# Last attention layer of a four-layer graph kernel, done in one pass over the edges; the per-node output pass moved to earlier layers

## The edit

- The dense node pass leaves `a3`. Its first part (x plus the constant row) is made in `cb`: a load and a store of 512 KB per chunk, two 128x512 products, two constant rows and a copy on ScalarE. Its second part (the root product, plus that sum) is made in `rb`: two loads and a store of 512 KB, eight products, one activation and one VectorE addition of 128 x 1024 per chunk.
- `a3`, `s3` and `w3` become one block, `layer3`: VectorE keeps a running maximum, weighs and sums the rows of a chunk (`total`) between the variance and the normalisation of the next chunk, and GpSimd scatters chunk c and then gathers chunk c + 3. The rows h and the table `fin` no longer pass through memory; a state of 66 floats per edge is stored instead.
- `carry_state` takes the place of the last `carry`; `skewed` is used with a lag of 0; a few small index steps move in `edge_structure`.

```diff
                             sp.dma_start(edge_cols(idx_last, c), ptr[c.k][:, :]).then_inc(x_out[c.k], 16)
+                        else:
+
+                            free(sp, n_made, c)
+                            sp.dma_start(nx[c.k][0:parts(c), :].rearrange("p (t d) -> p t d", d=D),
+                                         nodes_of(A["x"], c)).then_inc(nx_in[c.k], 16)
...
                     def late(c):
                         ready(sp, s_ready, c)
                         sp.dma_start(edge_cols(result, c), (s if first else y)[c.k][:, :, :]).then_inc(s_out[c.k], 16)
+                        if not first:
+                            ready(sp, ny_ready, c)
+                            sp.dma_start(nodes_of(x_kept, c), ny[c.k][0:parts(c), :, :]).then_inc(ny_out[c.k], 16)
...
+                        if not first:
+                            ready(act, n_made, c)
+                            free(act, ny_out, c, 16)
+                            nc.scalar.activation(ny[c.k][:, :, :], o_ps[c.k][:, :].rearrange("p (t d) -> p t d", d=D),
+                                                 ACT.Copy).then_inc(ny_ready[c.k], 1)
...
+                        if not first:
+
+                            ready(pe, nx_in, c, 16)
+                            free(pe, ny_ready, c)
+                            for half in range(2):
+                                part = slice(half * T * D, (half + 1) * T * D)
+                                nc.tensor.matmul(o_ps[c.k][:, part], ident[:, :], nx[c.k][:, part],
+                                                 start=True, stop=False, skip_group_check=True)
+                                last = add_row(o_ps[c.k][:, part], ADD_INACTIVE)
+                            last.then_inc(n_made[c.k], 1)
...
+                        if not first:
+
+                            free(sp, nht_ready, c)
+                            sp.dma_start(nz[c.k][:, :], z_nodes[bass.ds(c.index, 1)]
+                                         .rearrange("o p n -> (o p) n")).then_inc(nz_in[c.k], 16)
+                            if isinstance(c.half, int) and c.half == 0:
+                                keep(c)
...
                         ready(sp, s_ready, c)
                         sp.dma_start(edge_cols(rows(result), c), y[c.k][:, :, :]).then_inc(s_out[c.k], 16)
+                        if not first:
+                            ready(sp, ny_ready, c)
+                            sp.dma_start(nodes_of(out, c), ny[c.k][0:parts(c), :, :]).then_inc(ny_out[c.k], 16)
+                            if not (isinstance(c.index, int) and c.index + 2 >= CH):
+
+                                keep(at(c.half + 1, c.k))
+
+                    def keep(c):
+                        sp.dma_start(nx[c.k][0:parts(c), :].rearrange("p (t d) -> p t d", d=D),
+                                     nodes_of(x_kept, c)).then_inc(nx_in[c.k], 16)
...
+                            ready(act, nz_in, c, 16)
+                            free(act, n_made, c)
+                            nc.scalar.activation(nht[c.k][:, :], nz[c.k][:, :], ACT.Relu, bias=bn_col[:, 1:2],
+                                                 scale=bn_col[:, 0:1]).then_inc(nht_ready[c.k], 1)
...
+                        if not first and not (isinstance(c.index, int) and c.index == 0):
+                            inactive(prev(c))
+
+                    def inactive(c):
+
+                        ready(pe, nht_ready, c)
+                        ready_prev(pe, ny_ready, c)
+                        for j in range(TN // 2):
+                            last = nc.tensor.matmul(o_ps[:, j * P:(j + 1) * P], nht[c.k][:, j * P:(j + 1) * P],
+                                                    wblock[:, ROOT2, :], start=True, stop=True)
+                        last.then_inc(n_made[c.k], 1)
...
+                        if not first:
+                            ready(dve, n_made, c)
+                            ready(dve, nx_in, c, 16)
+                            free(dve, ny_out, c, 16)
+                            dve.tensor_tensor(ny[c.k][:, :, :].rearrange("p t d -> p (t d)"), o_ps[:, :],
+                                              nx[c.k][:, :], ALU.add).then_inc(ny_ready[c.k], 1)
...
+
+                    def put(c):
+                        take_rows(pool, to, out_all, to_in, scattered, c, behind_cols)
+                        ready(pool, y_ready, c)
+                        pool.sem_inc(begun, 1)
+                        for t in range(T):
+                            scatter_valid(pool, out, to[c.k][:, t:t + 1], y[c.k][:, t, :]).then_inc(scattered[c.k], 16)
+                    following(pool, CH, get, put)
+                    for k in range(2):
+                        pool.wait_ge(scattered[k], 16 * T * (CH // 2 + (1 - k)))
...
+                    def step_on(c, nxt):
+                        if c is not None:
+                            turn_out(c)
+                        if nxt is not None:
+                            squares(act, xc[nxt.k][:, :, :], sq[nxt.k][:, :, :], centred, squared, nxt)
+                        if c is not None:
+                            ready(act, argued, c)
+                            nc.scalar.activation(power[c.k][:, :, :], power[c.k][:, :, :],
+                                                 ACT.Exp).then_inc(weighed[c.k], 1)
+                        if nxt is not None:
+                            deviation(act, var[nxt.k][:, :], sd[nxt.k][:, :], summed, rooted, nxt)
+                    passing(act, CH, step_on)
...
+                    def grade(c):
+
+                        ready(dve, tanhed, c)
+                        v = m[c.k][:, :, :]
+                        st.mark(dve.tensor_scalar(stop[:, :], cur[c.k][:, SAME_NEXT, :], 1.0, HUGE,
+                                                  ALU.subtract, ALU.mult))
+                        st.mark(dve.tensor_copy(high[c.k][:, T:T + 1], high[1 - c.k][:, 0:1]))
+                        st.link(dve.tensor_tensor(v, v, rb(W_OUT, T), ALU.mult))
+                        st.link(dve.reduce_sum(score[:, :], v, AX.X))
+                        dve.sem_inc(m_used[c.k], 1)
+                        st.link(dve.tensor_tensor_scan(high[c.k][:, T - 1::-1], stop[:, ::-1], score[:, ::-1],
+                                                       high[c.k][:, T:T + 1], ALU.add, ALU.max))
+                        st.mark(dve.tensor_tensor(power[c.k][:, 1, :], high[c.k][:, 1:T + 1], stop[:, :], ALU.add))
+                        st.link(dve.tensor_tensor(power[c.k][:, 0, :], score[:, :], high[c.k][:, 0:T], ALU.subtract))
+                        st.link(dve.tensor_tensor(power[c.k][:, 1, :], power[c.k][:, 1, :], high[c.k][:, 0:T],
+                                                  ALU.subtract))
+                        dve.sem_inc(argued[c.k], 1)
+
                     def back(c):
                         variance(dve, sq[c.k][:, :, :], var[c.k][:, :], squared, summed, c)
+                        if not (isinstance(c.index, int) and c.index == 0):
+                            total(prev(c))
                         ready(dve, rooted, c)
                         st.link(dve.reciprocal(mean[c.k][:, :], sd[c.k][:, :]))
                         free(dve, h_turned, c)
-                        free(dve, h_out, c, 16)
                         for a in range(2):
                             st.mark(dve.scalar_tensor_tensor(h[c.k][:, :, a, :], xc[c.k][:, a * T:(a + 1) * T, :], 0.0,
                                                              bc(mean[c.k][:, a * T:(a + 1) * T], T), ALU.max, ALU.mult))
                         st.wait()
                         dve.sem_inc(h_ready[c.k], 1)
...
+                    def total(c):
+
+                        ready(dve, weighed, c)
+                        st.mark(dve.tensor_copy(wh[c.k][:, :, D:D + 1], power[c.k][:, 0, :, None]))
+                        st.link(dve.tensor_tensor(wh[c.k][:, :, 0:D], h[c.k][:, :, 0, :], bc(power[c.k][:, 0, :], T),
+                                                  ALU.mult))
+                        free(dve, s_out, c, 16)
+                        st.mark(dve.tensor_copy(s[c.k][:, :, D + 1:D + 2], high[c.k][:, 0:T, None]))
+                        before = s[1 - c.k][:, 0, 0:D + 1]
+                        for t in reversed(range(T)):
+                            st.link(dve.scalar_tensor_tensor(s[c.k][:, t, 0:D + 1], before, power[c.k][:, 1, t:t + 1],
+                                                             wh[c.k][:, t, :], ALU.mult, ALU.add))
+                            before = s[c.k][:, t, 0:D + 1]
+                        dve.sem_inc(s_ready[c.k], 1)
+                        st.link(dve.reciprocal(share[:, :, None], s[c.k][:, :, D:D + 1]))
+                        free(dve, scattered, c, 16 * T)
+                        st.link(dve.tensor_tensor(y[c.k][:, :, :], s[c.k][:, :, 0:D], bc(share[:, :], T), ALU.mult))
```

(75 more changed lines are left out.)

253 lines of the change are left out of this document (160 added, 93 removed).

## The computation

```python
h = maximum(layernorm(x), 0)
hc = tanh(concat([h[src], h[dst]]) @ W_attn.T + b_attn)
e = hc @ w_out
m = segment_max(e, dst);  ex = exp(e - m[dst])
alpha = ex / segment_sum(ex, dst)[dst]
x = x + segment_sum(alpha[:, None] * h[src], dst)
```

## The kernel as it stood

| what | value |
|---|---|
| median of 3 runs (lowest to highest) | 6625.26 us (6597.21 to 6632.9) |
| the profiled execution: its time, its span | 6621.9 us, 6620.1 us |
| busy shares: PE, DVE, ACT, POOL | 54%, 70%, 27%, 50% |
| `cb`, from the trace | about 1440 to 1995 us |
| `rb` | about 4500 to 5195 us |
| `a3` | about 5205 to 6035 us |
| `s3` | about 6035 to 6080 us |
| `w3`, with the last carry | about 6080 to 6620 us |
| traffic over the span | 773.30 MB, mean 117 GB/s |

### One profiled run, no edit

How to read it: one execution, slowest core, us unless ns; L and a number is a source line. 1 busy time by engine, 2 the same in 40 slices (tenths; PEclk the granted TensorE clock), 3 DMA queues, 4 the chain that set the end, 5 groups by cost and what they waited for, 6 DMA issues and landing times. The chain is left out here.

```text
span 6620.1 us, 85973 instructions
## 1 busy us (share of the span) xinstructions
PE 3607.0 (54%) x21651; PEld 3203.4 (48%) x21674; DVE 4605.5 (70%) x9318; ACT 1774.8 (27%) x3389; POOL 3293.0 (50%) x3462
## 2 busy tenths in 40 slices
PE   6425532222225777894001888886999588884000
PEld 3212222222225777894001888886999576763000
DVE  9868856645556888886886788875777577775332
ACT  0013321110002333331332333332333244442000
POOL 6534457767774433430002455425666355552777
PEclk8756665555556777765555899897899666665555
DMA  2136633323334444440223677756777599993332
GB/s 49 38 107 187 186 107 78 79 58 48 48 47 96 109 102 101 103 105 21 84 90 100 141 151 157 154 125 111 159 155 153 137 231 225 232 233 106 92 91 77
DMA packets 649193, 773.30 MB, mean 117 GB/s; under 512 B 321338, under 2 KB 340994, under 8 KB 649136
## 3 DMA queue, kind: packets, MB, share of 16 engines
q1 hardware_dynamic: 543512, 671.85, 30.6%
q0 software_dynamic: 100928, 99.76, 19.5%
q10 hardware_dynamic: 4696, 1.07, 0.1%
HBM read 427.94 MB, written 348.54 MB: 117 GB/s over the span
## 5 line engine op out<-in xcount | busy, mean ns | idle before, releaser
L793 POOL DMA_INDIRECT a_g<-sum0b,a_idx x392 | 382.6, 976 | 550.3 <-DVEq L1715 435.8
L793 POOL DMA_INDIRECT ra_g<-act,ra_idx x392 | 404.7, 1032 | 396.6 <-DVEq L2243 281.3
L366 PE MATMUL c_t_ps<-ident,turn 128*128 128x128 f32 x4 | 1.9, 475 | 1022.0 <-DVEq L356 1022.0
L793 POOL DMA_INDIRECT a_g<-sum2b,a_idx x392 | 382.1, 975 | 351.4 <-DVEq L2566 237.0
L804 POOL DMA_INDIRECT out<-w_y,w_idx x392 | 400.6, 1022 | 228.0 <-issue 119.6
L793 POOL DMA_INDIRECT rb_g<-sum2a,rb_idx x392 | 400.1, 1021 | 222.9 <-issue 109.7
L366 PEld LDWEIGHTS c_t_ps<-ident,turn 128*128 128x128 f32 x4 | 0.7, 183 | 1023.1 <-DVEq L356 1023.1
L1766 PE MATMUL a_m_ps<-wrel,a_by_rel 128*128 128x64 f32 x3136 | 484.1, 332 | 0.0
L1766 PEld LDWEIGHTS a_m_ps<-wrel,a_by_rel 128*128 128x128 f32 x3136 | 478.5, 247 | 0.0
L793 POOL DMA_INDIRECT cb_g<-sum0a,cb_idx x392 | 409.9, 1046 | 133.6 <-issue 124.4
L793 POOL DMA_INDIRECT ca_g<-x_info,ca_idx x392 | 376.8, 961 | 159.9 <-issue 114.6
(11 more groups left out here) (532 smaller groups left out, 11149.4 us busy)
## 6 DMA issues: line engine op xcount, KB each, us to landing
x_info<-nf_x SPq DMA_DIRECT2D x48, 528.0 KB, 2.7
z_nodes<-nf_z SPq DMA_DIRECT2D x49, 512.0 KB, 3.2
a_nz<-z_nodes SPq DMA_DIRECT2D x49, 512.0 KB, 5.6
nf_x<-in_x SPq DMA_DIRECT2D x48, 512.0 KB
a_nx<-in_x SPq DMA_DIRECT2D x48, 512.0 KB, 6.3
out<-a_ny SPq DMA_DIRECT2D x48, 512.0 KB
xs<-ca_g SPq DMA_DIRECT2D x49, 256.0 KB
sum0a<-ca_s SPq DMA_DIRECT2D x49, 256.0 KB, 2.8
```

Of the source, the lines that this page charges most:

```text
L366: nc.tensor.transpose(result[:, 0:P], turn[:, :], ident[:, :]).then_inc(turned, 1)
L793: return pool.indirect_dma_start(out=tile, out_offset=None, in_=dram_t, in_offset=bass.IndirectOffsetOnAxis(ap=idx, axis=0))
```

## A guess before measuring

GpSimd was to limit the joined block, with DMA traffic pricing the relational one: 6625 - 275 + 150 + 20 + 8 (index steps) = 6528 us, put at 6540 for more coupling, range 6440 to 6645 us.

## Measured

The edit cost 2.0% of the run time.

The changed kernel takes 6748.14 us (median of 4 runs, 6741.69 to 6751.97) against 6611.24 us (4 runs, 6596.41 to 6632.9) before: a ratio of 1.0203, 95% interval 1.0167 to 1.024. It is 2% slower. The profiled execution has a span of 6739.8 us against 6620.1.

What follows compares the result with a forecast made beforehand.

Steps and rivals of the forecast that it cites:

- the joined block: Scores, softmax and weighting made one: 1415 us become 1140, 275 us less, with GpSimd as the limit.
- the relational block: Second relational convolution: the added node work costs 3.1 us a chunk, 150 us.
- That traffic would be what limits the block: Second relational convolution: 1.5 MB more a chunk, with the present 2.1 MB, is what saturated DMA in the scores.
- The 62 to 90% of DMA: Second relational convolution before the change: DMA was read as 62 to 90% busy, TensorE 20 of 20 us.
- GpSimd's time a chunk: Scores, softmax and weighting joined: 16 issues and their gaps take about 21.3 us a chunk, 22 with coupling to VectorE.
- The second convolution of layer 0: GpSimd limits there at 11.1 us a chunk; most of the added node work hides, costing 20 us.
- The strongest way to the other side: Joined block at 25 us a chunk, relational at 18.5: about 6740 us; slower by over 0.5% had chance 0.12.
- The loop over TensorE and tanh: Joined block: normalised rows, TensorE at low clock, tanh, grade and total to the next normalisation, 25 us a chunk.

## Review

### Why the prediction was wrong

The forecast was 6540 us (6440 to 6645), faster; measured were 6748, slower by 2.0%. The main cause of the slowdown is an order of instructions on ScalarE in the second relational convolution: the activation added for the node pass stands there ahead of the copies of the root products out of PSUM (the root results). With that one activation moved behind them, and all the rest of the change in place, the kernel took 6596.17 us, 0.3% below the kernel before (0.997, 0.9949 to 0.9991), and the block took 760 us instead of 912. The forecast itself missed by more than this. Of its 208 us, the largest part is the joined block (scores, softmax and weighting), which saved 142 us less than forecast; the relational block cost 64 us more. There the order cost 152 us, and the rest of the added work 88 us less than the 150 that it was given.

- **The relational block, forecast +150 us (3.1 us a chunk), measured +214 us (698 to 912).** The step that failed is the price of the node pass as work alone: 2.5 us of products and some traffic a chunk. Where the new activation stood in ScalarE's queue, and so the wait that it makes and what this does to TensorE's clock, was put at nothing. The products were right, 2.5 us a chunk. But ScalarE stood 11.4 us a chunk in front of the activation, which waits for TensorE to finish the node products of the chunk before. It held back the root results, whose products had long been made, and so stopped TensorE, which needs their PSUM space, 1.2 us in every chunk. The mean granted clock fell from 0.92 to 0.82 in the block, and the unchanged relation products went from 7.9 to 9.7 us a chunk. The forecast had read a stretch of the kernel before with TensorE busy all of the time at the full clock (1.00) for the whole block. With the order mended the clock was 0.93 and the products were back at 7.9 us. With the order left as it was and seven of eight added products left out, the clock was 0.74 and the block still took 849 us (one run). So of the 214 us, 152 go away with the order, 3.1 us a chunk. The lower clock carries the larger part of them, 1.8 us on relation products and 0.4 us on node products a chunk, against 0.7 us of idle time.
- **That traffic would be what limits the block.** This was the reason given for 3.1 rather than 2.5 us. In the changed kernel it did not: the DMA engines were busy 83%. With the order mended they were busy 97% at 247 GB/s and the block took 760 us, and leaving out seven eighths of the added products on top left it at 754. So without the wait all the added work costs 56 to 62 us, less than half of the 150 that were forecast, and the products hardly any of it. That it is the traffic rests on the 97%; no run took the traffic away. The 62 to 90% of DMA in the kernel before was also more than the one row behind it shows (62%); over the middle of the block the mean was 77%.
- **The joined block, forecast -275 us, measured -133 us.** That GpSimd, which issues the gathers and scatters, would hold it was right: with seven of eight scatters left out (one run) a chunk went from 24.8 to 20.3 us, and VectorE's waits for gathers vanished. The term that failed is GpSimd's time a chunk: 21.3 us of issues, 22 with coupling, against 24.8. (Its own figures, 0.98 to 1.02 us an issue and 0.3 us between two, give 20.8 to 21.2.) Two costs are missing in it. First, it took issue times from blocks in which an issue that meets a VectorE instruction with two operands in SBUF waits little for it: one a chunk took 1.11 us in the mean under the centring of the scores before, two a chunk 1.15 us in the weighting. Joined, 4 of 16 a chunk begin under such an instruction, with more of it left, and take 1.28 to 1.91 us instead of 0.94 to 0.98: 2.6 us a chunk. With one operand each of the centring, the normalising and the output addition in PSUM, the issues under the centring and the normalising were back at 0.98 and 0.94 us and the kernel went from 6748 to 6690 us. Second, the two index copies a chunk were put at nothing; they cost 0.44 us and 1.2 us of extra gap. With the indices loaded by DMA the block took 100 us less and the kernel 6628 us.
- **The second convolution of layer 0, forecast +20 us, measured +21 us.** The reading was right, that most of the added work hides; the equal numbers are in part luck. In the six experiments, which left this block as it was in the changed kernel, it took 20 to 36 us more than before.
- **The strongest way to the other side was put at 6740 us,** near what was measured, and its chunk times were too: 25 us in the joined block (24.8 measured), 18.5 us in the relational block (18.6). That is luck, for neither mechanism occurred. The loop over TensorE and tanh that was to take the 25 us takes at most 20.3, by the kernel with one scatter of eight; the DMA that was to take the 18.5 us takes at most 14.8, by the kernel with the order mended and one product of eight.

### What to carry to other kernels

When a pass is added to a block that an engine fills, look first where each new instruction stands in the queue of every engine, and what it waits for: an instruction that waits for the end of the busiest engine's chunk, queued ahead of results that this engine needs, closes a ring of waits, and on TensorE its short stops cost more here through the clock (2.2 us a chunk) than by themselves (0.7 us). Put such an instruction behind everything that is ready sooner. When two blocks limited by different engines are joined, ask under which instructions of the other engine the limiting engine's work will begin: the same issue took 0.98 us or 1.91 us here. And count the small steps between the large ones with the gaps that follow them.

### What was not expected of the hardware

- **Less work on TensorE lowered its clock.** In the relational block, with the order as in the change, leaving out seven of eight node products brought the mean granted clock from 0.82 to 0.74, and the relation products from 9.7 to 10.0 us a chunk; with the order mended the same cut brought it from 0.93 to 0.86. (Each of the two kernels with fewer products ran once.) In 750 us of the changed kernel all 17 falls came behind a stop of 1.1 to 1.4 us, and most lasted 17 us, about a chunk; 26 other stops of that kind brought none, and what tells the two apart is open. The Trainium skill, page TensorE: Matmul & The Clock Gate, section A second HAM failure mode: psum-queue depth-cycling, describes a kernel whose clock swings between its two levels because the engine idles briefly between groups of matmuls, and whose throughput suffers from the swings. The trace agrees: the clock swings between 1.0 and 0.5, with a mean of 0.82.
- **Two SBUF operands on VectorE hold up an indirect DMA issue on GpSimd.** An issue that begins under the centring (x minus its mean) takes 1.913 us; with its mean, and some other operands of the block, in PSUM, 0.98 us; under a reduction over the same 128 x 1024 values, 0.98 to 1.00 us. The issue ends 0.8 to 0.9 us after VectorE's instruction does, whether it began 0.2 us into it (1.91 us) or 1.0 us into it, as in the scores before (1.07 us). The Trainium skill, page SBUF — State Buffer, section Who interferes with whom, says that a VectorE instruction with at most one SBUF input, outside its two-port modes, does not contend with GpSimd; the run with the mean in PSUM agrees, with 0.98 us.
- **An index copy on GpSimd costs several times its length:** 0.20 to 0.24 us of copy, and then 0.88 to 0.97 us to the next issue, where 0.30 is usual. Why is open.
